# First attention and feed-forward in one block, with the last batch's end among the first group's steps

**Profile.** One profiled execution on the slowest core, in us unless ns is written; L12 is line 12 of the kernel. 1 busy time (PEld: TensorE's weight loads), 2 busy tenths in 40 slices (PEclk: granted clock), 3 DMA queues, 4 the chain that ended last, 5 costly groups with the idle time before them and its releaser, 6 DMA issues. The chain is left out here.

```text
span 862.6 us, 14254 instructions
## 1 busy us (share of the span) xinstructions
PE 744.9 (86%) x4236; PEld 310.4 (36%) x4265; DVE 584.2 (68%) x1098; ACT 399.6 (46%) x744; POOL 353.8 (41%) x354
## 2 busy tenths in 40 slices
PE   3988888829999999979899999999992399999993
PEld 1433344314444444322122222322222255555551
DVE  3668786565858586858788898898848255555552
ACT  1344433306555555436677776776772122222220
POOL 1544556200111113143756658756566023333332
PEclk9899999868999999989999999999995699999998
DMA  7899730022463637813333445434425569888964
GB/s 257 288 106 238 275 125 1 0 89 92 147 215 142 220 135 271 284 38 96 97 98 93 114 96 161 125 91 120 137 107 185 108 109 133 124 124 128 121 100 61
DMA packets 114150, 117.51 MB, mean 136 GB/s; under 512 B 54808, under 2 KB 78232, under 8 KB 113824
## 3 DMA queue, kind: packets, MB, share of 16 engines
q1 hardware_dynamic: 102976, 94.48, 38.5%
q0 software_dynamic: 10384, 22.02, 15.1%
q10 hardware_dynamic: 720, 0.13, 0.1%
HBM read 43.61 MB, written 59.56 MB: 120 GB/s over the span
## 5 line engine op out<-in xcount | busy, mean ns | idle before, releaser
L1235 ACT ACTIVATE t_room<-l_b 128x512 f32<-128x512 f32 x256 | 139.0, 594 | 42.5 <-PE l_b L1130 41.8
L1743 POOL DMA_INDIRECT out<-ex_y,t_tag x39 | 61.2, 1568 | 123.1 <-DMA out<-ex_y,t_tag 61.0
L1639 PE MATMUL ex_hp<-w1h,h_stack 128*128 x312 | 77.4, 317 | 17.2 <-DVE ex_hl L1692 16.7
L1308 DVE TENSOR_REDUCE l_negm<-l_a 128x2 f32<-128x1024 f32 x64 | 75.3, 1220 | 7.9 <-PE l_a L1075 7.9
L1308 DVE TENSOR_REDUCE h_negm<-l_a 128x2 f32<-128x1024 f32 x56 | 66.0, 1221 | 11.9 <-PE l_a L1075 11.9
L1678 ACT ACTIVATE ex_hf<-ex_pre 128x352 f32<-128x352 f32 x39 | 19.4, 496 | 117.5 <-DVE ex_pre L1698 117.5
L1659 PE MATMUL ex_yp<-w2h,ex_ht 128*128 (+1 forms) x215 | 68.9, 380 | 3.2 <-DVE ex_ht L1703 3.0
L598 PE MATMUL f_gp<-f_xt,wg 128*128 128x512 fp8e4 x256 | 67.4, 387 | 3.8 <-ACT f_y L648 2.7
L1141 PE MATMUL l_pv<-t_room,l_vt 128*32 128x512 f32 x512 | 70.3, 622 | 0.0
L1149 PE MATMUL l_sm<-t_room,ones_f 128*32 128x512 f32 x512 | 69.5, 615 | 0.0
L598 PE MATMUL f_up_ps<-f_xt,wg 128*128 128x512 fp8e4 x256 | 67.0, 385 | 0.0
(11 more groups left out here) (245 smaller groups left out, 1495.2 us busy)
## 6 DMA issues: line engine op xcount, KB each, us to landing
slots_x<-empty SPq DMA_DIRECT2D x8, 2376.0 KB, 11.3
slots_x<-empty SPq DMA_DIRECT2D x7, 2112.0 KB, 13.3
h_stack<-h_parts SPq DMA_DIRECT2D x96, 64.0 KB
l_stack<-l_parts SPq DMA_DIRECT2D x96, 64.0 KB, 2.0
f_stage<-in_w SPq DMA_DIRECT2D x8, 704.0 KB, 4.1
l_ctx<-in_ctx SPq DMA_DIRECT2D x8, 512.0 KB, 7.4
f_stage<-in_w SPq DMA_DIRECT2D x8, 512.0 KB
h_kf<-in_ctx SPq DMA_DIRECT2D x16, 256.0 KB, 3.2
```

What stands on the lines that cost most here:

```text
L1235: act.activation(weights_at(u, c, h)[:, :], B[t % 2][:, :], ACT.Exp, scale=SCALE).then_inc(b_ok, 1)
L1308: dve.tensor_reduce(negm[u % 2][:, 2 * half:2 * half + 2, j], A[half][:, :, :], AX.X, ALU.max, negate=True)\
L1639: mm = pe.matmul(HP[i % 2][:, 0:H], xt[i % AHEAD][:, xp * FC + f, :], w1p[wp][:, bass.ds(e, 1), f * H:(f + 1) * H], start=k == 0, stop=k = ...
L1743: pool.indirect_dma_start(out=out, out_offset=bass.IndirectOffsetOnAxis(ap=tags[i % TAGS][:, 0:1].bitcast(U32), axis=0), in_=y[i % YS][:, ...
```

**Timings so far.**

| | before |
|---|---|
| median of 3 runs | 860.32 us (859.69 to 865.04) |
| profiled execution, its own time | 864.3 us |
| profiled execution, span | 862.6 us |
| mean granted TensorE clock | 0.942 |
| PE busy | 744.9 us (86%) |
| DVE busy | 584.2 us (68%) |
| ACT busy | 399.6 us (46%) |
| POOL busy | 353.8 us (41%) |

**Computes.**

```python
def _L0_xattn_ref(input1, input2, ...):          # input1 = layernorm(x), input2 = ctx, per batch b of 8
    theta_x = einsum('ld,bdt->btl', theta_w, input2) + theta_b
    phi_x = einsum('ld,bdt->blt', phi_w, input1) + phi_b[:, None]
    p = softmax(einsum('btl,bls->bts', theta_x, phi_x), axis=-1)
    g_x = einsum('ld,bdt->btl', g_w, input1) + g_b
    t_x = einsum('bts,bsl->blt', p, g_x)
    mu, var = mean(t_x, axis=(1, 2)), var(t_x, axis=(1, 2))     # over all 128 x 512 of a batch
    h = relu((t_x - mu) * rsqrt(var + LN_EPS) * ln_gamma + ln_beta)
    return einsum('ol,blt->bot', out_w, h) + out_b[None, :, None] + input2

def _L0_ffn_ref(x, w_gating, w_linear):          # all products of float8 e4m3 operands
    activations = gelu(_qdot(x, w_gating[0])) * _qdot(x, w_gating[1])
    return _qdot(activations, w_linear)

x = x + _L0_xattn_ref(_layernorm(x), ctx, ...)
x = x + _L0_ffn_ref(_layernorm(x), ...)
x = x + _L1_xattn_ref(_layernorm(x), ctx, ctx, ...)
x = x + _L1_ffn_ref(_layernorm(x), ...)
```

**Patch.** Both stages now share one block, one set of PSUM banks (`Banks`) and one set of group operands (`GroupOperands`, the preparing functions moved out of the feed-forward unchanged). The attention's buffers become views into the space of the expert weights (`Room`): `late` for what the last batch still needs during group 0, `early` for the rest. The last two steps of the pipeline go. Group 0's statistics, normalising and widening stand in the attention's last full step (i = 7), where other steps prepare the next batch. After that step TensorE runs the transposes of group 0, the value product of the last batch and the projection of the one before; the last batch's mean, variance, normalisation and projection are run at chosen steps `m` of group 0. The clearing of the attention's semaphores moves to the next block.

```diff
@@ latent_attention, steps
             step(B - 1, 1, B // 2 - 1, True, True, True, False)
-            step(B, 0, B // 2, False, True, True, False)
-            step(B + 1, 1, B // 2, False, False, True, False)
@@ TensorE
+            mean_of(pe, B - 1)
+            pe.wait_ge(res_ok, 2 * B - 4)
+            G.turn(pe, 0)
+            variance_of(pe, B - 1)
+            pe.wait_ge(exp_ok, TC * B)
...
+            for c in range(TC):
+                mm = pe.matmul(PV[:, :], gx[:, c, :], pt[:, c, :], start=c == 0, stop=c == TC - 1)
+            mm.then_inc(pv_ps, 1)
+            pe.wait_ge(row_sum, B)
+            pe.wait_ge(t1_ok, B - 1)
+            pe.matmul(SM[:, :], ones_f[:, :], psa[:, :], start=True, stop=True).then_inc(sum_ps, 1)
+            pe.wait_ge(G.xt_ok, 2)
+            out_of(pe, B - 1)
+
+        def last_tensor(pe, m):
+            if m == 3:
+                mean_of(pe, B)
+            if m == 6:
+                variance_of(pe, B)
+            if m == 12:
+                out_of(pe, B)
+            if m == G.HC - 1:
+                pe.wait_ge(res_ok, 2 * B)
@@ ScalarE
+            G.spread(act, 0)
+            relu(act, B - 1)
+            act.wait_ge(sum_ps, B)
+            act.activation(ln_s[:, :], SM[:, :], ACT.Ln).then_inc(ln_s_ok, 1)
...
+            act.activation(r0[:, :], ln_s[:, :], ACT.Exp, scale=-1.0).then_inc(r0_ok, 1)
+
+        def last_scalar(act, m):
+            if m == 0:
+                biased(act, B)
+            if m == 10:
+                relu(act, B)
@@ VectorE, step
                 if now and more:
                     statistics(i + 1)
+                elif now:
+                    dve.wait_ge(res_ok, G.G)
+                    for r in range(G.G):
+                        G.statistics(dve, X, 0, r)
+                    G.aggregate(dve, 0)
...
                 if now and more:
                     normal_rows(i + 1)
+                elif now:
+                    G.normal_rows(dve, X, 0, range(G.G))
                 if back:
+                    normalized(dve, i)
                 if now and more:
                     low_x(i + 1, 1 - par)
+                elif now:
+                    G.widen(dve, 0)
@@ VectorE, after the steps
+            deviations(dve, B - 1)
+            variance(dve, B - 1)
+            centred(dve, B - 1)
+            scale_and_shift(dve, B)
+            normalized(dve, B)
+
+        def last_vector(dve, m):
+            if m == 0:
+                added(dve, B - 1)
+            if m == 1:
+                spread_of(dve, B)
+            if m == 3:
+                deviations(dve, B)
+            if m == 6:
+                variance(dve, B)
+            if m == 7:
+                centred(dve, B)
+            if m == 12:
+                added(dve, B)
@@ GpSimd
+            for k, part in enumerate((psa, psb)):
+                pool.wait_ge(exp_ok, TC * (B - 1) + 2 * k + 2)
+                pool.wait_ge(sum_ps, B - 1)
+                pool.tensor_tensor(part[:, :], pt[:, 2 * k, :], pt[:, 2 * k + 1, :], ALU.add).then_inc(half_sum, 1)
+            root_of(pool, B - 1)
+            pool.wait_ge(half_sum, 2 * B)
+            pool.tensor_tensor(psa[:, :], psa[:, :], psb[:, :], ALU.add).then_inc(row_sum, 1)
+
+        def last_gpsimd(pool):
+            root_of(pool, B)
+            scale_and_shift(pool, B + 1)
@@ gated_ffn, the same on TensorE, ScalarE, VectorE; GpSimd after power(g + 1)
+                    if g == 0:
+                        last.tensor(pe, m)
...
-            groups(pe, group, turn)
+            groups(pe, group)
@@ program
+        late = Room(EW.w1[0][:, 2:E, :].rearrange("p e k -> p (e k)").bitcast(F32))
+        early = Room(*(part[:, :, :].rearrange("p e k -> p (e k)").bitcast(F32) for part in (EW.w1[1], EW.w2[0], EW.w2[1])))
+        two = ExitStack()
+        banks = Banks(nc, two, D)
+        ops = GroupOperands(nc, two, banks, ident_b, neg_half, D, HID // P)
+        block = two.enter_context(nc.Block())
```

More of the change, by code:

```diff
@@ L1 @@
+import math
 from contextlib import ExitStack
+from dataclasses import dataclass
 import concourse.bass as bass
@@ L36, in wait_apart, with __init__, take, ps @@
     eng.nop(nofuse=True)
-def latent_attention(nc, X, ident_b, ones_f, mean_f, neg_half, x_in, ctx_in, w, load_ffn, fill, B, S, D, L):
+class Room:
+    def __init__(self, *areas):
+        self.areas, self.at = areas, [0] * len(areas)
+    def take(self, shape, dt=F32):
+        count = math.prod(shape[1:])
+        words = -(-count * (2 if dt == BF16 else 4) // 32) * 8
+        k = next(k for k, area in enumerate(self.areas) if self.at[k] + words <= area.shape[1])
+        at = self.at[k]
+        self.at[k] += words
+        view = self.areas[k][:, at:at + words]
+        view = (view.bitcast(dt) if dt != F32 else view)[:, 0:count]
+        if len(shape) == 3:
+            return view.rearrange("p (a b) -> p a b", a=shape[1])
+        if len(shape) == 4:
+            return view.rearrange("p (a b c) -> p a b c", a=shape[1], b=shape[2])
+        return view
+@dataclass
+class LastBatch:
+    tensor: object
+    scalar: object
+    vector: object
+    gpsimd: object
+class Banks:
+    def __init__(self, nc, st, D):
+        def ps(name, shape):
+            return st.enter_context(nc.psum_tensor("ps_" + name, shape, F32))
+        self.R = [ps(f"r{k}", [P, D]) for k in range(2)]
+        self.A = ps("a", [P, 2, D])
+        self.ST = [ps(f"st{k}", [P, D]) for k in range(2)]
+        self.PV, self.SM = ps("pv", [P, D]), ps("sm", [P, D])
+def latent_attention(nc, block, banks, G, late, early, X, ident_b, ones_f, mean_f, neg_half, x_in, ctx_in, w, load_ffn, fill, B, S, D, L, st):
     DC = S // P
     TC = D // P
-    st = ExitStack()
-    spent = []
-    with st:
+    if True:
         def sb(name, shape, dt=F32):
-            return st.enter_context(nc.sbuf_tensor("l0_" + name, shape, dt))
-        def ps(name, shape, dt=F32):
-            return st.enter_context(nc.psum_tensor("l0_" + name, shape, dt))
+            return early.take(shape, dt)
+        def kept(name, shape, dt=F32):
+            return late.take(shape, dt)
         def sem(name):
-            spent.append(st.enter_context(nc.semaphore("l0_" + name)))
-            return spent[-1]
+            return st.enter_context(nc.semaphore("l0_" + name))
         wt = sb("wt", [P, 3, DC, L])
[L65 to L68, removed]
         ctxb = [sb(f"ctx{k}", [P, DC, D]) for k in range(2)]
@@ L88, in latent_attention @@
         ln_s, r0, sr, rs = (sb(n, [L, D]) for n in ("ln_s", "recip", "sr", "rs"))
[L89 to L99, removed]
+        wo = kept("wo", [L, S])
+        bias = kept("bias", [P, 5])
+        gamma = kept("gamma", [L, D])
+        beta = kept("beta", [L, D])
+        tx, txb, h = kept("tx", [L, D]), kept("txb", [L, D]), kept("h", [L, D])
+        tst = kept("tst", [L, 6])
+        tmv = kept("tmv", [L, 2])
+        dev = kept("dev", [L, 2])
+        trs = kept("trs", [L, 1])
+        R, ST, PV, SM = banks.R, banks.ST, banks.PV, banks.SM
+        A = [banks.A[:, k, :] for k in range(2)]
         x_ok = [sem(f"x{k}") for k in range(3)]
@@ L155, in _, with mean_of, variance_of, out_of @@
                 load(pair * 2 + 1, 1)
+        def mean_of(pe, n):
+            pe.wait_ge(taggr_ok, n)
+            pe.wait_ge(sr_ok, n)
+            pe.matmul(SM[:, 0:1], mean_f[:, :], tmv[:, 0:1], start=True, stop=True).then_inc(mean_ps, 1)
+        def variance_of(pe, n):
+            pe.wait_ge(dev_ok, 3 * n)
+            pe.matmul(SM[:, 1:2], mean_f[:, :], dev[:, 1:2], start=True, stop=True).then_inc(var_ps, 1)
+        def out_of(pe, n):
+            pe.wait_ge(h_ok, n)
+            for o in range(2):
+                pe.wait_ge(res_ok, 2 * n - 2)
+                pe.matmul(A[o][:, :], wo[:, o * P:(o + 1) * P], h[:, :], start=True, stop=True).then_inc(out_ps, 1)
         @block.tensor
@@ L220, in step @@
                     for o in range(2):
[L221 to L224, removed]
+                        pe.wait_ge(max_ok, TC * i + TC - 1 + o)
                         pe.matmul(A[o][:, :], wo[:, o * P:(o + 1) * P], h[:, :], start=True, stop=True).then_inc(out_ps, 1)
@@ L312, in scale_and_shift, with deviations, variance, centred @@
             eng.tensor_tensor(txb[:, :], txb[:, :], beta[:, :], ALU.add).then_inc(bet_ok, 1)
+        def deviations(dve, n):
+            dve.wait_ge(mean_ps, n)
+            dve.tensor_tensor(dev[:, 0:1], tmv[:, 0:1], SM[:, 0:1], ALU.subtract).then_inc(dev_ok, 1)
+            dve.wait_ge(dev_ok, 3 * n - 2)
+            dve.tensor_tensor(dev[:, 1:2], dev[:, 0:1], dev[:, 0:1], ALU.mult).then_inc(dev_ok, 1)
+            dve.wait_ge(dev_ok, 3 * n - 1)
+            dve.tensor_tensor(dev[:, 1:2], dev[:, 1:2], tmv[:, 1:2], ALU.add).then_inc(dev_ok, 1)
+        def variance(dve, n):
+            dve.wait_ge(var_ps, n)
+            dve.tensor_scalar(dev[:, 0:1], SM[:, 1:2], EPS, None, ALU.add).then_inc(var_ok, 1)
+        def centred(dve, n):
```

(191 more changed lines are left out.)

65 lines of the change are left out of this document (17 added, 48 removed).

**Estimate beforehand.** A chain of short steps, not an engine, was taken to bound the kernel here; 16.6 us from an earlier first gate matmul plus 5 for clock minus 4 paid by the first group gave 17.6 less: 842.5 us, between 836 and 850.

**Outcome.** Faster: a run takes 2.6% less time than it did.

| | before | after |
|---|---|---|
| median | 860.54 us (859.69 to 865.04, 4 runs) | 839.79 us (839.57 to 840.42, 4 runs) |
| ratio after / before | | 0.9741, 95% interval 0.9710 to 0.9772 |
| profiled execution, its own time / span | 864.3 / 862.6 us | 840.42 / 838.7 us |
| mean granted TensorE clock | 0.942 | 0.954 |

The account below looks back on a forecast made before the run.

Parts of the forecast that it names:

- That a chain and no engine bounds this stretch: Last attention exponential (159.6 us) to first feed-forward matmul (196.5): 36.9 us bound by a chain of short steps, not an engine.
- TensorE work 14.3 us before the first gate product: TensorE work left before the first gate matmul: statistics products 1.2 us, transposes 1.9, value product 6.4, sums 1.6, projection 3.2.
- A higher clock takes off 5 us more, an estimate: Around the first gate matmuls: value product half as long at full clock, some slow gate matmuls gone, together 5 us.
- VectorE's 6 us more in the last step delay the chain by 3, semaphore hops and reciprocals by 3 more: Attention's last step: of VectorE's 6 us more, 3 delay the chain; 3 more are added for semaphore hops and reciprocals.
- The first group pays 3 us on TensorE and 1 of stalls: First feed-forward group: a projection and two small products cost TensorE 3 us; VectorE's about 6 us more allow 1 of stalls.
- Nothing later gives it back: After the first group: the 17.6 us saved stay saved, since TensorE is full from there.
- The way to a slower kernel, a clock at half through the whole group: First group: chain hops hold the in-order engines, half clock for 27 us of matmuls; about 870 us, slower by over 1%: 0.02.

**Why the gain was forecast, and its size underestimated.**

The forecast was 842.5 us, 836 to 850; measured were 839.79. The main cause is that two chains that ran one after the other, with TensorE mostly waiting, left the path. They are the second half of the last batch (its normalisation and projection) and the preparation of the first feed-forward group; from the last exponential to the first feed-forward product the trace has 11.23 us where it had 36.87. Up to about 8 us of the gain are the low clock that came with the hollow: with useless matmuls in TensorE's waits the kernel before became 7.8 us faster without either move. With both moves undone but the shared block kept, the kernel took 0.9981 of the time before (0.9955 to 1.0007); with only the preparation moved 0.9900 (0.9869 to 0.9931), with only the last batch's end moved 0.9865 (0.9817 to 0.9912), with both 0.9741 (0.9710 to 0.9772).

- That a chain and no engine bounds this stretch: held. The changed kernel computes the same, and ahead of the first gate product its TensorE waits once, 3.53 us; the kernel before waits six times there, 20.4 us in all.
- "TensorE work 14.3 us before the first gate product": it took 9.1 (163.97 to 173.07). Part of this was the clock: the value product was counted at 6.4 us and took 5.13, the transposes 1.9 and 1.13; the projection was counted at 3.2 and stood 1.7 us on TensorE. The sum used durations at half clock, though in the same trace the sums and the projection right behind the value product had run at full clock (1.02 and 1.88 us), and then set 5 us against them in one lump, so this term and the next must be read together.
- "A higher clock takes off 5 us more, an estimate": too small. Set against that lump are the 5.2 us between 14.3 and 9.1, and 2.9 us in the group (its gate stretch took 30.51 us before and takes 27.63 at full clock): 8.1 us for 5. With useless matmuls put into TensorE's waits, and nothing else changed, the kernel before took 0.9910 of its time (0.9875 to 0.9944), which is 7.8 us. The changed kernel doesn't get all that the full clock could give: its value product still took 5.13 us where it takes 3.68 at the full clock.
- "VectorE's 6 us more in the last step delay the chain by 3, semaphore hops and reciprocals by 3 more": this is the term that was mis-sized most plainly besides the clock. The last step became 1.63 us longer (20.55 against 18.92), and TensorE then waited 2.1 us from the last exponential's end, 3.8 us where 6 were counted. The 2.1 us have an owner: VectorE takes the last batch's statistics at 162.95 us, 2.1 us after ScalarE finished their input (160.87), since it runs the group's widening (1.67 us) and a residual addition (1.40 us) first. The reciprocals, for which part of the 3 us was meant, are not ahead of the gate products at all: VectorE finishes them at 172.8 to 175.0 while the first gate products run.
- "The first group pays 3 us on TensorE and 1 of stalls": at the full clock and with no foreign work the gate stretch of the group takes 27.63 us (the kernel with TensorE kept busy); it takes 29.97 with the last batch's end in it, so the price is 2.3 us and no stall shows. The second part of the group takes 15.76 us in both. Between 190 and 200 us VectorE was busy 9.83 of 10 us, and TensorE was busy all 10 without a wait.
- "Nothing later gives it back": held to a microsecond or two, 619.8 and 619.9 us from the second group's first gate product to the end, where other variants with the same rest took 618.7 to 621.4.
- The way to a slower kernel, a clock at half through the whole group, did not come: the granted clock is 1.00 in every window from 170 us to the end of the group's products.

The forecast gain was 17.6 us. Between the two traces it was 24.5: 25.6 less from the last exponential to the first gate product, 0.5 less in the group, 1.6 more in the last step. The three terms close that gap: 3.1 us for the clock, 2.2 for the delays and 1.7 for the group's price, added to 17.6, give 24.6. All three erred the same way. By the medians the gain was 20.75, and most of what lies between 24.5 and 20.75 is not the change's: the profiled execution of before, from which the forecast was worked out, was 3.8 us above its median. So it is partly luck that 842.5 lies so near 839.79. One place where such an amount can arise is seen: with both moves undone the value product ran in 3.68 us, in the profiled execution of before it took 6.41.

What made the last step longer is itself readable. In the changed kernel's timeline, a small VectorE cast on the path and the GpSimd addition that runs beside it:

```profile
153.66 2.36 POOL L597 TENSOR_TENSOR X<-X,w1l 128x1024 f32<-128x1024 f32 x1
...
154.33 1.72 DVE L517 CAST w1l<-w1l 128x4 bf16<-128x4 f32 x1
```

And the same two in the kernel before:

```profile
150.30 2.36 POOL L458 TENSOR_TENSOR X<-X,l_ctx 128x1024 f32<-128x1024 f32 x1
...
153.32 0.17 DVE L389 CAST l_mhl<-l_negm 128x4 bf16<-128x4 f32 x1
```

The cast of four columns took 0.17 us when GpSimd was done, and 1.72 us, up to GpSimd's last moment (156.02), when it came in the middle. The group's four statistics on VectorE (2.46 us) and its reciprocal root on GpSimd (1.25 us) delay what GpSimd does before its addition, so the addition slides onto the cast. The cast's 1.55 us more are nearly all of the last step's 1.63. The kernel with only the preparation moved shows the pair again (1.71 us, last step 20.55 us), and with the preparation taken out of the step both are gone (0.17 us, 18.93 us). The Trainium skill, "SBUF — State Buffer", section "Who interferes with whom", says that copies, casts and tensor_scalar of VectorE can need a port that it shares with GpSimd and that whoever comes second blocks fully; these traces agree.

**What to carry to other kernels.**

Where two stages meet, measure the time from the last product of one to the first of the other, and write down for each wait whether it needs the stage before at all: here the first group needed nothing of the last batches, and the last batch's rows are read only in the last of the four groups. Price such a hollow with the clock's share in it: putting useless matmuls into the waits, one short experiment, shows how much of it is the low clock. Don't price the moved work by rows taken at half clock and correct it in one lump; take each duration at the clock at which it will run.

**What the runs showed of the hardware.**

The granted clock fell after two short waits, and the cost shows in the matmuls behind them. Windows of the kernel before, of 2 us each:

```profile
158.00:160.00 2.00, 1.39 (x7) 0.57 (x5) 0.93 (x3) 1.55 (x3) 0.28 (x1) 1.00 0.00 0
160.00:162.00 2.00, 0.00 (x0) 0.00 (x0) 1.93 (x3) 0.00 (x0) 2.00 (x2) 0.85 0.00 0
162.00:164.00 2.00, 1.73 (x4) 1.22 (x5) 0.37 (x2) 0.00 (x0) 1.92 (x3) 0.50 0.00 0
164.00:166.00 2.00, 2.00 (x3) 0.72 (x3) 1.77 (x3) 0.00 (x0) 0.06 (x1) 0.50 0.00 0
166.00:168.00 2.00, 2.00 (x4) 0.70 (x3) 0.16 (x1) 0.63 (x1) 0.00 (x0) 0.50 0.00 0
168.00:170.00 2.00, 2.00 (x6) 1.04 (x5) 0.00 (x0) 0.00 (x0) 0.00 (x0) 0.94 0.00 0
```

TensorE had waited 0.52 and 2.36 us with one small product between, and the value product behind it ran at 1.2 GHz (0.50) until 168 us. In the kernel with both moves undone waits of 0.52 and 1.33 us left the clock at 1.00 through the value product, and with only the last batch's end moved the same 0.53 and 1.33 us brought it to 0.50 (value product 5.26 us): the same pattern of waits can go either way. In the changed kernel the clock was still 1.00 during the wait of 3.53 us and fell only behind it (0.76 from 164 to 166 us, 0.50 to 168, 0.89 to 170), while TensorE was busy. The times of the kernel before go with its clock: of 16 executions the shortest had 856.80 us at a mean clock of 0.951, the longest 865.72 at 0.944. The changed kernel, with fewer waits, had four within 0.85 us; four are few for a spread. The Trainium skill, "TensorE: Matmul & The Clock Gate", section "What's actually happening", says that "the default state is throttled, and activity releases the throttle"; the kernel with useless matmuls in its waits agrees, with 1.00 in every window from 160 to 200 us.

What stays open: whether the rest of TensorE's wait in the changed kernel (3.53 us, and 1.45 us of clock behind it) can be had, for instance by taking the last batch's statistics ahead of the group's widening, which was not tried; and whether the 1.6 us that remain with both moves undone are real.
